# Dense node groups moved out of the attention and combination stages into a stage of their own with the source gathers; the last stage only scatters

## The edit

Attention and combination lose their tail groups. `gcn` keeps 49 tail groups of 512 rows, now the first ones. A new stage, `last_gather`, gathers the source rows of the last layer and stores them to `messages` in DRAM, beside the other 49 tail groups. `gin` loads these rows with a plain DMA and GpSimd only scatters there.

```diff
-TAIL_FIRST, TAIL_SECOND = 25 * 512, 49 * 256
+TAIL_FIRST = 49 * 512
...
-class TailInPsum(Tail):
...
 # attention: tail = TailInPsum(...) and hosted(tail, ...) on all engines are gone;
 # its own work runs in the same order, without duties placed between tail groups
-        tail = TailInPsum(kit, k, ctx, "att", psum[2:7], 0, TAIL_FIRST)
...
 # gat_combine
-        tail = Tail(kit, k, ctx, "gbt", B[4:8], TAIL_FIRST, TAIL_FIRST + TAIL_SECOND, 2)
...
-                steps(pool, k.NG, LAG, lambda at: rounds(at, [(3, tail.scale_on_pool(pool)), (4, scale_out)]))
+                steps(pool, k.NG, LAG, lambda at: rounds(at, [(4, scale_out)]))
...
-                    (1, tail.turn(pe)), (2, tail.project(pe)), (3, product), (1, tail.hidden(pe)), (1, turn_d), (1, turn_v)]))
+                    (3, product), (1, turn_d), (1, turn_v)]))
...
-                    (1, tail.copy_x(act)), (3, spread), (1, tail.relu(act, 0)), (1, tail.relu(act, 1)), (1, copy_own),
-                    (2, tail.spread(act))]))
+                    (1, copy_own), (3, spread)]))
...
 # gcn
-        tail = Tail(kit, k, ctx, "gct", B[2:6], TAIL_FIRST + TAIL_SECOND, k.N, G)
+        tail = Tail(kit, k, ctx, "gct", B[2:6], 0, TAIL_FIRST, G)
...
+def last_gather(kit, k, out):
+    nc = kit.nc
+    LAG = 4
+    with ExitStack() as ctx:
+        XS = [kit.sb(f"lg_XS{b}", [T, W], F32, ctx) for b in range(2)]
+        B = [ctx.enter_context(nc.psum_tensor(f"lg_bank{i}", [T, 512], F32)) for i in range(4)]
+        src_g = Gather(kit, ctx, "lg_src", k.srcp_i, k.tab[3], XS)
+        tail = Tail(kit, k, ctx, "lgt", B, TAIL_FIRST, k.N, G)
+        stored = [kit.sem(f"lg_stored{b}") for b in range(2)]
...
+                steps(pool, k.NG, LAG, lambda at: rounds(at, [
+                    (1, src_g.fed_stage(pool, lambda g, h, b: [(stored[b], h * 16)]))]))
...
+                def store(g, h, b):
+                    src_g.wait(sp, h, b)
+                    sp.dma_start(edge_rows(k.messages, g, 0), tiles(XS[b])).then_inc(stored[b], 16)
+                steps(sp, k.NG, LAG, lambda at: rounds(at, [
+                    (0, src_g.feed(sp)), (0, tail.load(sp)), (2, store), (4, tail.store(sp, out))]))
...
+                steps(pe, k.NG, LAG, lambda at: rounds(at, [
+                    (1, tail.turn(pe)), (2, tail.project(pe)), (1, tail.hidden(pe))]))
...
+                steps(act, k.NG, LAG, lambda at: rounds(at, [
+                    (1, tail.copy_x(act)), (2, tail.spread(act)), (1, tail.relu(act, 0)), (1, tail.relu(act, 1))]))
...
+                steps(dve, k.NG, LAG, lambda at: rounds(at, [(2, tail.add(dve)), (3, tail.scale(dve))]))
...
 # gin
-        src_g = Gather(kit, ctx, f"{name}_src", k.srcp_i, k.tab[3], XS)
...
-                steps(pool, k.NG, LAG, lambda at: rounds(
-                    at, [(1, src_g.fed_stage(pool, lambda g, h, b: [(m_sum, g - 1)])), (LAG, put_rows)]))
+                steps(pool, k.NG, LAG, lambda at: rounds(at, [(LAG, put_rows)]))
...
+                def load_s(g, h, b):
+                    need(sp, m_sum, g - 1)
+                    sp.dma_start(tiles(XS[b]), edge_rows(k.messages, g, 0)).then_inc(s_in[b], 16)
...
-                    (0, load_e), (0, src_g.feed(sp)), (2, load_x), (4, load_places)]))
+                    (0, load_e), (1, load_s), (2, load_x), (4, load_places)]))
...
-                    src_g.wait(pe, h, b)
+                    pe.wait_ge(s_in[b], (h + 1) * 16)
...
         gcn(kit, k, out)
         kit.end_phase()
+        last_gather(kit, k, out)
+        kit.end_phase()
         gin(kit, k, edge_attr, out, E)
```

More of the change, by code:

```diff
@@ L1460, in hosted @@
[L1460 to L1468, removed]
 def two_streams(eng, n1, n2, lag, body):
@@ L1776, in _, with attention @@
                     (3, take), (2, subtract), (3, select([0, 1])), (1, flow_back), (3, select([2, 3]))]))
-def attention(kit, k, M, out):
+def attention(kit, k, M):
     nc = kit.nc
@@ L1805, in attention @@
         with nc.Block() as block:
[L1806 to L1809, removed]
             @block.gpsimd
             def _(pool):
[L1813 to L1824, removed]
+                pool.wait_ge(act_out, 1)
+                pool.wait_ge(flowed, 1)
+                for n in range(M // 4):
+                    at = slice(n * W, (n + 1) * W)
+                    nc.gpsimd.tensor_tensor(peak[:, at], peak[:, at], own[:, at], ALU.add).then_inc(with_own, 1)
             @block.scalar
@@ L1828, in _ @@
                 beta = k.beta[:, :, :].rearrange("p (c j) h -> p j c h", c=CHUNKS)
[L1830 to L1849, removed]
+                act.wait_ge(act_in, 1)
+                nc.scalar.activation(own[:, :], peak[:, :], ACT.Exp, scale=-1.0).then_inc(act_out, 1)
+                act.wait_ge(act_in, 2)
+                nc.scalar.activation(score[:, :], score[:, :], ACT.Exp).then_inc(act_out, 1)
+                for n in range(M // 4):
+                    act.wait_ge(out_mul, n + 1)
+                    p = psum[n % 2][:, 0:4 * CHUNKS * H].rearrange("p (j c h) -> p j c h", j=4, h=H)
+                    for j in range(4):
+                        ins = nc.scalar.activation(beta[:, 4 * n + j, :, :], p[:, j, :, :], ACT.Copy)
+                    ins.then_inc(out_took, 1)
             @block.vector
@@ L1889, in _ @@
             def _(pe):
[L1890 to L1898, removed]
@@ L1900, in scan @@
-                def scan():
-                    sc.pe_scan(pe)
-                def weigh(*some):
-                    def duty():
-                        for n in some:
-                            pe.wait_ge(factors, n + 1)
-                            need(pe, out_took, n - 1)
-                            for j in range(4):
-                                t = 4 * n + j
-                                ins = nc.tensor.matmul(psum[n % 2][:, j * CHUNKS * H:(j + 1) * CHUNKS * H],
-                                                       score[:, t * T:(t + 1) * T], k.head_w[:, :], start=True, stop=True)
-                            ins.then_inc(out_mul, 1)
-                    return duty
@@ L1915, in _ @@
-                hosted(tail, [(1, tail.turn(pe)), (2, tail.project(pe)), (1, tail.hidden(pe))],
-                       {(4, 0): [turn_scores], (5, 2): [scan], (8, 0): [scan], (12, 0): [scan], (14, 1): [scan],
-                        (17, 0): [weigh(0)], (17, 2): [weigh(1)], (18, 1): [weigh(2)], (18, 2): [weigh(3)],
-                        (19, 2): [weigh(4)], (20, 2): [weigh(5)], (21, 2): [weigh(6)]})
+                pe.wait_ge(spread_out, 1)
+                for n in range(M // 4):
+                    need(pe, took, n - 1)
+                    for j in range(4):
+                        ins = nc.tensor.transpose(psum[n % 2][0:Q, j * T:(j + 1) * T],
+                                                  by_tile[:, 4 * n + j, :, :].rearrange("p c n -> p (c n)"), k.ident[:, :])
+                    ins.then_inc(turned, 1)
@@ new lines, in _ @@
+                for _ in range(4):
+                    sc.pe_scan(pe)
+                for n in range(M // 4):
+                    pe.wait_ge(factors, n + 1)
+                    need(pe, out_took, n - 1)
+                    for j in range(4):
+                        t = 4 * n + j
+                        ins = nc.tensor.matmul(psum[n % 2][:, j * CHUNKS * H:(j + 1) * CHUNKS * H],
+                                               score[:, t * T:(t + 1) * T], k.head_w[:, :], start=True, stop=True)
+                    ins.then_inc(out_mul, 1)
@@ L1921, in across, with gat_combine @@
 def across(ap):
     return ap.rearrange("p (t a) -> p t a", a=1).to_broadcast([ap.shape[0], ap.shape[1], H])
-def gat_combine(kit, k, out):
+def gat_combine(kit, k):
     nc = kit.nc
@@ L1935, in gat_combine @@
         Z, V, XD, XDT, AG, OUT, OUTN = (pair(n) for n in "Z V XD XDT AG OUT OUTN".split())
-        B = [ctx.enter_context(nc.psum_tensor(f"{name}_bank{i}", [T, 512], F32)) for i in range(8)]
-        tail = Tail(kit, k, ctx, "gbt", B[4:8], TAIL_FIRST, TAIL_FIRST + TAIL_SECOND, 2)
+        B = [ctx.enter_context(nc.psum_tensor(f"{name}_bank{i}", [T, 512], F32)) for i in range(4)]
         norm = Spread(kit, ctx, f"{name}_sp")
@@ L1970, in _ @@
                 steps(sp, k.NG, LAG, lambda at: rounds(at, [
-                    (0, load), (0, tail.load(sp)), (4, tail.store(sp, out)), (LAG, store)]))
-                tail.finish(sp)
+                    (0, load), (LAG, store)]))
                 for b in range(2):
@@ L2040, in _ @@
                 steps(dve, k.NG, LAG, lambda at: rounds(at, [
-                    (1, weigh), (2, tail.add(dve)), (4, scale), (1, total), (2, tail.invert(dve))]))
+                    (1, weigh), (4, scale), (1, total)]))
 def gcn(kit, k, out):
@@ L2132, in _ @@
                     (2, tail.add(dve)), (4, add_bias), (4, mix), (2, total), (3, tail.scale(dve)), (5, scale)]))
+def last_gather(kit, k, out):
[7 more added lines that the diff above has]
+        stored = [kit.sem(f"lg_stored{b}") for b in range(2)]
```

(30 more changed lines are left out.)

## The program it belongs to

```python
edge_index = stack([src, dst])
x = layernorm(x + L0(x, edge_index))               # two SAGE convolutions
x = layernorm(x + L1(x, edge_index, edge_type_3))  # three relations x four heads of attention
x = layernorm(x + L2(x, src, dst))                 # normalised sum over edges, then @ weight
x = layernorm(x + L3(x, edge_attr_16, src, dst))   # the last layer:

e = (edge_feat @ We1 + be1) @ We2 + be2
msg = relu(e + node_feat[src])
pooled = segment_sum(msg, dst)
h = (1.0 + eps) * node_feat + pooled
h = relu(bn(h @ Wm1 + bm1)) @ Wm2 + bm2
return bn(h)
```

## The kernel as it stood

| | us |
|---|---|
| median of three runs | 2843.73 (2841.14 to 2843.75) |
| the profiled execution, its own time | 2832.77 |
| span of its profile | 2831.1 |

### One profiled run, no edit

The page is one execution under the profiler, slowest core; times in us unless marked ns, Lnnn a source line. Parts: engine busy times, 40 slices in busy tenths (PEclk is TensorE's granted clock), DMA queues, the critical chain, the costliest instruction groups (busy, mean ns, idle before and its releaser), DMA issues. The chain is left out here.

```text
span 2831.1 us, 62629 instructions
## 1 busy us (share of the span) xinstructions
PE 2274.0 (80%) x12841; PEld 1721.1 (61%) x12927; DVE 1969.9 (70%) x5149; ACT 1836.3 (65%) x7126; POOL 1706.6 (60%) x1802
## 2 busy tenths in 40 slices
PE   1599999999995656699977878897888869788886
PEld 1276666676664656455555678885666646555554
DVE  6689999999996888699975445554777823333333
ACT  0389999999994666555546657665777734444443
POOL 1177677677774777577724322225666557777776
PEclk9599999999997999799988999999999978898888
DMA  1078888888885777455521268885666622222221
GB/s 35 16 225 270 263 267 261 264 270 260 268 270 164 202 197 201 124 147 147 148 63 65 72 176 228 227 226 156 203 203 199 196 63 69 72 70 72 69 72 54
DMA packets 586428, 463.77 MB, mean 164 GB/s; under 512 B 104785, under 2 KB 482760, under 8 KB 586330
## 3 DMA queue, kind: packets, MB, share of 16 engines
q1 hardware_dynamic: 541992, 375.11, 43.5%
q0 software_dynamic: 43904, 87.26, 11.8%
q10 hardware_dynamic: 462, 0.60, 0.1%
HBM read 233.76 MB, written 231.34 MB: 164 GB/s over the span
## 5 line engine op out<-in xcount | busy, mean ns | idle before, releaser
L962 POOL DMA_INDIRECT dn_XD<-x,dn_ends x196 | 192.6, 983 | 156.5 <-DMA x_own<-dn_XD 106.9
L840 POOL DMA_INDIRECT gi_XS<-tab,gi_src_now x196 | 206.3, 1052 | 102.8 <-issue 58.5
L822 POOL DMA_INDIRECT gc_XS<-tab,gc_src_now x196 | 202.4, 1033 | 102.2 <-PE gc_bank L759 60.8
L962 POOL DMA_INDIRECT dn_XS<-x,dn_ends x196 | 203.4, 1038 | 98.5 <-DMA dn_ends<-ends_i 52.0
L1041 PE MATMUL dn_bank<-pair_mix,dn_YT 128*128 128x256 f32 x784 | 197.0, 395 | 60.4 <-DVE dn_YT L1146 60.4
L2165 POOL DMA_INDIRECT out<-gi_OUT,gi_now x196 | 207.2, 1057 | 59.7 <-issue 59.1
L877 ACT ACTIVATE dn_sp_square<-dn_Y 128x128 f32<-128x128 f32 x784 | 230.5, 303 | 2.0 <-DVE dn_Y L1177 1.8
L822 POOL DMA_INDIRECT s_XS<-tab,s_src_now x196 | 191.4, 977 | 56.2 <-issue 45.1
L822 POOL DMA_INDIRECT ga_XS<-tab,ga_src_now x196 | 186.2, 950 | 62.1 <-issue 56.7
L1041 PEld LDWEIGHTS dn_bank<-pair_mix,dn_YT 128*128 128x128 f32 x784 | 142.0, 191 | 98.6 <-DVE dn_YT L1146 83.1
L857 DVE TENSOR_TENSOR_SCAN gi_AG<-same,gi_AG,gi_MS 128x512 f32<-128x512 f32 (+1 forms) x48 | 61.7, 1285 | 199.8 <-ACT gi_MS L2262 199.8
(11 more groups left out here) (426 smaller groups left out, 8003.1 us busy)
## 6 DMA issues: line engine op xcount, KB each, us to landing
dn_X<-x SPq DMA_DIRECT2D x98, 256.0 KB
tab<-dn_X1R SPq DMA_DIRECT2D x98, 256.0 KB
tab<-dn_H1R SPq DMA_DIRECT2D x98, 256.0 KB
tab<-dn_X2R SPq DMA_DIRECT2D x98, 256.0 KB
tab<-dn_X3R SPq DMA_DIRECT2D x98, 256.0 KB
x_own<-dn_XD SPq DMA_DIRECT2D x98, 128.0 KB
tab<-dn_HR SPq DMA_DIRECT2D x98, 128.0 KB
s_XD<-tab SPq DMA_DIRECT2D x49, 256.0 KB
```

The source lines that it names most:

```text
L822: pool.indirect_dma_start(self.bufs[b][:, j * T:(j + 1) * T], None, self.table, bass.IndirectOffsetOnAxis(ap=self.now[b][:, j:j + 1], axis ...
L840: pool.indirect_dma_start(self.bufs[b][:, j * T:(j + 1) * T], None, self.table, bass.IndirectOffsetOnAxis(ap=self.now[b][:, j:j + 1], axis ...
L962: pool.indirect_dma_start(buf[b][:, j * T:(j + 1) * T], None, x, bass.IndirectOffsetOnAxis(ap=ends[b][:, j, which:which + 1], axis=0)).the ...
```

## Expected

Each stage had its own limit: VectorE's chain in attention, transfers in combination, ScalarE-VectorE loop in gin, the tail's loop in the new stage. -61 - 79 - 135 + 324 = +49 us gave about 2893 us, range 2815 to 2960.

## Measured

New time over old: 1.0432, so slower.

The kernel after took 2964.73 us (median; 2960.20 to 2969.59), beside 2842.43 us for the kernel before in the same session: a ratio of 1.0432, 95% interval 1.0413 to 1.0451, so 4.3% slower. The forecast of 2893 us, with a range from 2815 to 2960, had the direction and was too low by 72 us.

What follows compares the result with a forecast made beforehand.

Steps and rivals of the forecast that it cites:

- Attention: expected 135 us: Attention stage: without tail groups its VectorE chain, busy 104.85 us, is left; 196 us falls to 135, 61 saved.
- the 30 that were put there for waits: Attention stage: some 30 us of waits for other engines, added to the VectorE chain's 104.85 us.
- Combination: expected 222 us: Combination stage: 49 groups at 4.1 us and 21 us of fill; 301 us falls to 222, 79 saved.
- a ceiling of 282 GB/s: Combination stage: DMA rate at full share; four transfers of 262 kB take 3.7 us a group, the next limit.
- gin, the last stage: expected 428 us: gin: 8.1 us a group and 31 us of fill; 563 us falls to 428, 135 saved.
- a loop through ScalarE and VectorE: gin: next limit once half of GpSimd's indirect DMAs go; one turn took 8.93 us, taken as 8.1 a group.
- The case for a faster outcome: gin at TensorE's 6.5 us a group, new stage at GpSimd's 5.3: about 2776 us; chance of faster 0.14.
- The new stage: expected 324 us: New stage, added whole: 49 groups at near 6.1 us and 25 us of fill make 324 us.
- projection, sum, squares and ReLUs: New stage: the tail's loop, with square root and hand-overs, sets the pace at near 6.1 us a group.
- GpSimd's gathers, the rival limit: New stage: four gathers of 1.043 us and 0.2 of issue each, 5.1 us a group; no separate chance given.
- The judgement that the work moved out of three stages was partly hidden there: Whole kernel: work partly hidden in three stages is paid in the open by the new stage; net +49 us.

## Afterwards

### Why the prediction had the direction and missed the size

**The main cause of the loss.** The change bought a stage of 359 us with 227 us taken from attention (74), combination (127) and gin (26). It was so bad a bargain because of two flights of loads of 256 KB. In gin, the last stage, the load of the own rows was issued behind the load of the gathered rows, which waited for a message product; the 3.5 us of flight then lay between that product and the next. In the new stage the projection of one group stood on TensorE behind the transposes of the next, which waited for a load. With both orders swapped and nothing else changed, the kernel took 2853.39 us, 1.0030 of the kernel before (1.0013 to 1.0047), where the change took 1.0432. Each swap alone gave part of it: 1.0144 with the loads of gin swapped, 1.0265 with the order on TensorE swapped.

**Attention: expected 135 us, took 122.** The reasoning held: without dense groups the chain on VectorE is left, busy 104.95 us, as before. The rest of the stage was 17 us and not the 30 that were put there for waits.

**Combination: expected 222 us, took 174.** This step failed. It made the transfers the next limit, at a ceiling of 282 GB/s, worked out as 214 GB/s over a DMA share of 0.76. In the window 1600 to 1700 us of the kernel after:

```profile
1600.00:1700.00 100.00, 95.25 (x783) 86.96 (x781) 85.46 (x126) 60.19 (x312) 32.23 (x31) 1.00 1.13 329
```

They ran at 329 GB/s with a share of 1.13, so the share is no scale on which a ceiling can be read. The stage went at 3.2 us a group and not at 4.1, and this was 48 us of the error, in the change's favour. What does limit it is open. TensorE was busy 95 of 100 us; yet it waited at times for VectorE, and VectorE in nearly every group for a store to land (1600 to 1700 us, 31 groups: total us, times, longest):

```profile
DVE gb_sp_rstd L885 <- DMA x_own<-gb_OUT: 8.2, 29, 0.5
PE gb_bank L772 <- DVE gb_OUT L1909: 3.0, 13, 0.5
```

**gin, the last stage: expected 428 us, took 537.** This is the step that failed most. The prediction said rightly that GpSimd would no longer set the pace, and then took a loop through ScalarE and VectorE (ReLU of the message, scan, own rows, residual sum, squares, and back to the ReLU), read from one turn of the trace, as the next limit, at 8.1 us a group. It left out the load of the own rows. In the change this load stands behind the one that waits for the message product, and the two close a round: issue of the two loads 0.8, flight 3.5, transposes 0.66, hidden products 1.72, message product 3.35, hand-overs 0.2, in all 10.25 us. It had to be read from the diff, as the new load makes it. But the trace of before held a sign. There the load of the own rows already stood behind one that waited, for a gather of GpSimd, and TensorE waited for it in 24 of some 28 groups, behind GpSimd's pace of 10.90 us (kernel before, 2400 to 2700 us):

```profile
PE gi_bank L759 <- DMA gi_XD<-tab: 51.9, 24, 3.7
```

With the round broken by the swap gin took 462 us, at 8.6 us a group. That this lies near the 8.1 of the forecast is in part luck, as the loop named does not set it: ScalarE waited for the message product in all 35 groups between 2500 and 2800 us. The round that does goes from the message product through ReLU, scan and own rows to the hidden products and the next message product. The case for a faster outcome had gin at TensorE's pace of 6.5 us a group; TensorE's own work was 8.1 us (335.84 us busy in 360, at 8.64 us a group).

The Trainium skill, in "DMA: Bandwidth & Descriptors", section "Rules for kernel authors", advises to issue a DMA early and wait for it late, so that its fixed cost is hidden. The trace agrees: the swap brought the load forward, and gin took 462 us instead of 537.

**The new stage: expected 324 us, took 359.** The round was taken as projection, sum, squares and ReLUs, 6.1 us. It exists: with the projection first in TensorE's order, two sums came 6.15 us apart and the stage took 321 us. The step that failed was to leave out the load, which TensorE's order put into the round and which made it 7.06 us. GpSimd's gathers, the rival limit, were rightly put below the pace (four times 1.043 and 0.2 us are 5.0 us, not 5.1, which changes nothing). They were not quite free: in one run without them the stage took 343 us.

**The sum.** The errors were -13, -48, +109 and +35 us, in all 83, which is 132 less the 49 that were forecast; the forecast missed the median by only 72, as the profiled execution of the kernel before (2832.77 us) lay some 10 us under its median. The error of the combination stage hid part of the others. The judgement that the work moved out of three stages was partly hidden there, and stands in the open in the new one, is borne out only in part: with the two flights out of the way the new arrangement costs almost the same as the old one. The direction came out as forecast, but for the most part through two rounds that the prediction did not have.

**What stays open.** Whether the arrangement can beat the kernel before was not tried; the message product in its other form (one product over 16 partitions with all 512 columns ahead of the four over 128) was run only beside the late load. There 49 times 1.2 us left the block, 59 us, and gin got 33 us shorter, because half of the turns had hidden products at the lower clock. Why the lower clock fell there so often was not tried. Nor was it tried which of TensorE and the transfers sets the 3.2 us a group of the combination stage.

### What to carry to other kernels

When a limit is taken away, look for the next one not only among the loops that the old trace shows: write down for every new load which event frees its buffer, what stands ahead of it in the issuing engine's list, and close the round to the next such event, with the flight of the load in it. Two buffers do not hide a flight if an engine's fixed order makes the consumer of one buffer wait for the arrival of the other. A load whose buffer is free should not stand behind one that waits for the consumer; here this one line of order was worth 2.5% of the whole kernel. And a wait that the trace of before shows off the limiting path, as TensorE's for this load, is the first candidate for the next limit.

### What the runs showed of the hardware

- In the combination stage, on one core with four transfers of 256 KB for each group of 3.2 us, DMA moved 329 GB/s, at a share of 1.13. No slice of the page of the kernel before shows more than 270. The Trainium skill, "DMA: Bandwidth & Descriptors", section "Measured (HBM→SBUF, 128 partitions, SWDGE, issued from GpSimd)", has 341 GB/s for single transfers of 1 MB; no such transfer was run here, but smaller ones in flight together come near that.
- The trace holds each float32 product as two records (x2). Products over 16 partitions that alternate with products over 128 cost TensorE 0.21 us a record at the full clock; alternating products over 128 partitions, of the same 128 columns, cost 0.11 us a record. The timeline of TensorE in gin of the kernel after:

```profile
2660.73 0.39 PE L2163 MATMUL gi_bank<-wm,gi_MA 128*128 128x128 f32 x2
2660.95 0.39 PE L2164 MATMUL gi_bank<-wm,gi_MB 128*128 128x128 f32 x2
...
2666.89 0.48 PE L2141 MATMUL gi_bank<-gi_EAT,we 16*128 16x128 f32 x2
2667.30 0.49 PE L2142 MATMUL gi_bank<-ident,gi_XS 128*128 128x128 f32 x2
2667.72 0.48 PE L2141 MATMUL gi_bank<-gi_EAT,we 16*128 16x128 f32 x2
```

  Starts are 0.22 us apart in the first case and 0.42 in the second. With the products over 16 partitions drawn together into one of 512 columns, the eight records over 128 took 1.10 us, 0.14 each. In this timeline each weight load starts with its product where the heights alternate, and 0.1 us ahead of it where they do not; that this is the cause was not tested alone.
- A shorter round can be eaten up in part by the clock. With 1.2 us of product taken out of each turn, and the wait for the load kept, turns with both hidden products at the full clock took 8.8 us and the others 10.8. The others were 20 of 40, where they had been 2 of 38 (and 5 of 37 in a second profile of the same stage). Ahead of these products TensorE had stood idle for 2 to 3 us, waiting for the load, in both kernels. The mean granted clock of the stage, 0.87, against 0.89 and 0.87, does not tell the two apart.
